# Closing layer norm of a sandwich block: aggregated variance, shift on GpSimd, residual adds split 6 to 10, running-sum products ahead of the last load

### What is the reference?

```python
def _layernorm(x, axis=-1, eps=1e-05):
    m = jnp.mean(x, axis=axis, keepdims=True)
    v = jnp.var(x, axis=axis, keepdims=True)
    return (x - m) / jnp.sqrt(v + eps)

# x: 16 x 256 tokens of 128 features, float32
x = x + _layernorm(attention(_layernorm(x)))       # fused, batch-normed qkv, causal softmax
x = x + _layernorm(moe_ffn(_layernorm(x)))         # 16 experts take 512 tokens each, plus a shared one
# in moe_ffn the experts' rows are scatter-added:
#   flat_out = zeros.at[topk_idx.reshape(-1)].add(eo.reshape(-1, d));  out = flat_out + shared
```

### What does the change do?

The mean and variance of each tile come from one `bn_aggr` per tile and one small add for each batch, in place of five small operations for each batch. GpSimd makes the shift in two small operations behind the power, in place of one on VectorE. GpSimd keeps 6 of 16 residual pairs instead of 11. TensorE makes all eight `hsum` products before it waits for the last plane, instead of four before and four between the others.

```diff
-        ON_DVE = (1, 5, 9, 13, 15)
+        ON_POOL = (0, 2, 3, 6, 7, 10)
...
-            def last_pow(n):
+            def last_shift(n):
                 lo, hi = LAST[n]
                 pool.wait_ge(fin_var, n + 1)
                 nc.gpsimd.tensor_tensor(fin_rstd[:, lo:hi], fin_veps[:, lo:hi], neg_half[:, 0:hi - lo],
                                         ALU.pow).then_inc(fin_pow, 1)
+                nc.gpsimd.tensor_scalar(fin_minus[:, lo:hi], fin_mv[:, lo:hi, 0], -1.0, None, ALU.mult).then_inc(fin_pow, 1)
+                pool.wait_ge(fin_pow, 2 * n + 2)
+                nc.gpsimd.tensor_tensor(fin_less[:, lo:hi], fin_minus[:, lo:hi], fin_rstd[:, lo:hi],
+                                        ALU.mult).then_inc(fin_shift, 1)
...
-                    if p not in ON_DVE:
+                    if p in ON_POOL:
...
-            last_pow(0)
+            last_shift(0)
             for n in range(1, len(LAST)):
-                last_pow(n)
+                last_shift(n)
                 last_adds(n - 1)
-            last_adds(len(LAST) - 1)
...
-            for b in range(4):
+            for b in range(8):
                 sum_before(b)
             for i, (lo, hi) in enumerate(LAST_LOADS):
                 pe.wait_ge(sum_loaded[i], 16)
                 for b in range(lo // 4, hi // 4):
                     nc.tensor.matmul(bank[b][:, :], ident[:, :], arrived[(NPL - 1) % 2][:, 4 * b:4 * b + 4, :],
                                      start=False, stop=True).then_inc(summed, 1)
-                    if b + 4 < 8:
-                        sum_before(b + 4)
...
-                made = hi + SMALL * n
-                dve.wait_ge(fin_step, made)
-                nc.vector.tensor_tensor(fin_sums[:, lo:hi, :], fin_stat[:, lo:hi, 1:3], fin_stat[:, lo:hi, 4:6],
-                                        ALU.add).then_inc(fin_step, 1)
...
-                nc.vector.scalar_tensor_tensor(out=fin_less[:, lo:hi], in0=fin_sums[:, lo:hi, 0], scalar=-0.5,
-                                               in1=fin_rstd[:, lo:hi], op0=ALU.mult, op1=ALU.mult).then_inc(fin_shift, 1)
+                dve.wait_ge(fin_step, lo + hi)
+                for i in range(lo, hi):
+                    nc.vector.bn_aggr(fin_mv[:, i, :], fin_stat[:, i, :]).then_inc(fin_step, 1)
+                dve.wait_ge(fin_step, 2 * hi)
+                nc.vector.tensor_scalar(fin_veps[:, lo:hi], fin_mv[:, lo:hi, 1], EPS, None, ALU.add).then_inc(fin_var, 1)
...
-            last_stats(*LAST[0])
-            last_var(0)
-            for n in range(1, len(LAST)):
-                lo, hi = LAST[n]
-                last_stats(lo, lo + 3)
-                last_shift(n - 1)
-                last_stats(lo + 3, hi)
+            for n in range(len(LAST)):
+                last_stats(n)
+                last_var(n)
                 if n >= 2:
                     last_add(n - 2)
-                last_var(n)
-            last_shift(len(LAST) - 1)
             for n in range(len(LAST) - 2, len(LAST)):
                 last_add(n)
```

More of the change, by code:

```diff
@@ L182, in build @@
         fin_stat = sb("fin_stat", [P, NT, 6])
[L183 to L186, removed]
+        fin_mv = sb("fin_mv", [P, NT, 2])
+        fin_minus = sb("fin_minus", [P, NT])
         fin_veps = sb("fin_veps", [P, NT])
@@ L473, in _ @@
             for g in range(NG):
-                on_dve = sum(p < 2 * g + 2 for p in ON_DVE)
-                sp.wait_ge(fin_ready_pool, 2 * g + 2 - on_dve)
-                need(sp, fin_ready_dve, on_dve)
+                on_pool = sum(p < 2 * g + 2 for p in ON_POOL)
+                sp.wait_ge(fin_ready_pool, on_pool)
+                need(sp, fin_ready_dve, 2 * g + 2 - on_pool)
                 sp.dma_start(out_v[:, 4 * g:4 * g + 4, :], x_sb[:, 4 * g:4 * g + 4, :]).then_inc(stored, 16)
@@ L1587, in _, with last_stats @@
                         add_plane(m, seg)
-            SMALL = 4
-            def last_stats(lo, hi):
+            def last_stats(n):
+                lo, hi = LAST[n]
                 for i in range(lo, hi):
@@ L1599, in last_var @@
                 lo, hi = LAST[n]
-                made = hi + SMALL * n
-                dve.wait_ge(fin_step, made)
-                nc.vector.tensor_tensor(fin_sums[:, lo:hi, :], fin_stat[:, lo:hi, 1:3], fin_stat[:, lo:hi, 4:6],
-                                        ALU.add).then_inc(fin_step, 1)
[L1604 to L1616, removed]
-                lo, hi = LAST[n]
-                dve.wait_ge(fin_pow, n + 1)
-                nc.vector.scalar_tensor_tensor(out=fin_less[:, lo:hi], in0=fin_sums[:, lo:hi, 0], scalar=-0.5,
-                                               in1=fin_rstd[:, lo:hi], op0=ALU.mult, op1=ALU.mult).then_inc(fin_shift, 1)
+                dve.wait_ge(fin_step, lo + hi)
[3 more added lines that the diff above has]
+                nc.vector.tensor_scalar(fin_veps[:, lo:hi], fin_mv[:, lo:hi, 1], EPS, None, ALU.add).then_inc(fin_var, 1)
             def last_add(n):
                 lo, hi = LAST[n]
-                for p in ON_DVE:
-                    if lo <= 2 * p < hi:
+                for p in range(lo // 2, hi // 2):
+                    if p not in ON_POOL:
                         dve.wait_ge(fin_normed, 2 * p + 2)
```

### Where does the old version spend its time?

One profiled execution on the slowest core, in us unless ns is written; L12 is line 12 of the kernel. 1 busy time (PEld: TensorE's weight loads), 2 busy tenths in 40 slices (PEclk: granted clock), 3 DMA queues, 4 the chain that ended last, 5 costly groups with the idle time before them and its releaser, 6 DMA issues.

```text
span 401.3 us, 6449 instructions
## 1 busy us (share of the span) xinstructions
PE 313.0 (78%) x1843; PEld 218.1 (54%) x1843; DVE 253.8 (63%) x743; ACT 168.0 (42%) x416; POOL 265.0 (66%) x316
## 2 busy tenths in 40 slices
PE   3979699995679998289999998866996789815820
PEld 1967588884535665156666775543664546602300
DVE  5844376665786667656667666762884657574573
ACT  2743577763347786034344443321442232100163
POOL 4436687878333344277787787687878788785274
PEclk9998999997589999589999999995999969976975
DMA  8600023332489996044545596856658464728524
GB/s 238 215 28 27 27 86 102 118 105 79 89 226 400 403 405 272 7 113 148 155 132 127 181 276 181 278 152 236 119 186 265 107 228 60 256 26 239 205 78 131
DMA packets 47277, 67.29 MB, mean 168 GB/s; under 512 B 12624, under 2 KB 33104, under 8 KB 47248
## 3 DMA queue, kind: packets, MB, share of 16 engines
q1 hardware_dynamic: 39200, 57.16, 42.0%
q0 software_dynamic: 7680, 8.92, 11.0%
q10 hardware_dynamic: 368, 0.86, 0.7%
HBM read 37.30 MB, written 25.43 MB: 156 GB/s over the span
## 4 chain that ended last, share of the span: by engine, by line
PE 32%; POOL 30%; issue 13%; DVE 11%; DMA 8%; ACT 3%; POOLq 1%; SPq 1%; ACTq 0%; DVEq 0%
POOL ffn_plane L644 15%; POOL xg L624 8%; PE bank L961 4%; PE bank L859 4%; PE bank L881 3%; PE bank L884 3%; DMA ffn_plane<-eo,place 3%; PE bank L937 2%; PE bank L939 2%; PE bank L938 2%; DMA x_sb<-in_x 2%; DMA xg<-token_table,idx 2%; POOL fin_rstd L665 1%; POOL rstd L598 1%; PE bank L726 1%
## 5 line engine op out<-in xcount | busy, mean ns | idle before, releaser
L644 POOL DMA_INDIRECT ffn_plane<-eo,place x64 | 89.9, 1405 | 20.7 <-issue 18.9
L624 POOL DMA_INDIRECT xg<-token_table,idx x64 | 69.5, 1086 | 26.5 <-issue 16.5
L1151 ACT ACTIVATE gelu<-bank 128x512 f32<-128x512 f32 x64 | 38.2, 597 | 82.9 <-PE bank L939 78.3
L961 PEld LDWEIGHTS bank<-w_down,hid 128*128 128x128 f32 x512 | 59.1, 192 | 6.2 <-issue 4.9
L961 PE MATMUL bank<-w_down,hid 128*128 128x128 f32 x512 | 60.3, 276 | 1.8 <-issue 1.7
L1535 DVE TENSOR_TENSOR hid<-gelu,bank 128x512 f32<-128x512 f32 x64 | 43.9, 686 | 19.8 <-PE bank L939 19.5
L937 PE MATMUL bank<-xgT_hi,w_gu_hi 128*128 128x512 f16 x128 | 50.5, 394 | 1.5 <-DVE xgT_lo L1509 1.5
L938 PE MATMUL bank<-xgT_lo,w_gu_hi 128*128 128x512 f16 x128 | 50.4, 394 | 0.0
L939 PE MATMUL bank<-xgT_hi,w_gu_lo 128*128 128x512 f16 x128 | 50.1, 392 | 0.0
L612 POOL TENSOR_TENSOR early<-early 128x512 f32<-128x512 f32 x16 | 21.0, 1314 | 35.3 <-ACT early L1127 35.3
L1509 DVE TENSOR_TENSOR xgT_lo<-bank,xgT_hi 128x512 f16<-128x512 f32 x16 | 11.1, 691 | 26.6 <-ACT xgT_hi L1146 26.6
(11 more groups left out here) (246 smaller groups left out, 699.1 us busy)
## 6 DMA issues: line engine op xcount, KB each, us to landing
ffn_plane<-hid SPq DMA_DIRECT2D x16, 1024.0 KB, 16.3
w_gu<-in_w_experts SPq DMA_DIRECT2D x16, 512.0 KB, 4.1
xT<-ffn_plane SPq DMA_DIRECT2D x16, 512.0 KB, 6.1
early<-ffn_plane SPq DMA_DIRECT2D x14, 512.0 KB, 6.5
w_down<-in_w_experts SPq DMA_DIRECT2D x16, 256.0 KB, 2.9
x_sb<-in_x SPq DMA_DIRECT2D x8, 256.0 KB, 5.1
xT_now<-xT SPq DMA_DIRECT2D x16, 128.0 KB, 2.0
token_table<-xr SPq DMA_DIRECT2D x16, 128.0 KB, 1.9
```

The source lines that it names most:

```text
L624: nc.gpsimd.indirect_dma_start(out=xg[:, k, t, :], out_offset=None, in_=table[:, :], in_offset=bass.IndirectOffsetOnAxis(ap=idx[:, n, t:t ...
L644: nc.gpsimd.indirect_dma_start(out=planes[plane_of(n)][:, :], out_offset=bass.IndirectOffsetOnAxis(ap=place[:, n, t:t + 1], axis=0), in_=e ...
L961: last = nc.tensor.matmul(made, hid[:, k, c, t * P:(t + 1) * P], w_down[:, k, c * P:(c + 1) * P], start=c == 0, stop=c == IC - 1)
L1151: nc.scalar.activation(gelu[:, c % 2, :], bank[2 + c % 2][:, :], ACT.Gelu, scale=1.0 / W_UP).then_inc(gelu_done, 1)
```

### How fast was the old version?

| | |
|---|---|
| time, median of 3 runs | 403.56 us (402.25 to 403.62) |
| profiled execution, its own time | 403.5 us |
| span of that profile | 401.3 us |
| busy share PE / DVE / POOL / ACT | 78% / 63% / 66% / 42% |
| ACT L1175, `scale*x+shift`, 32 tiles | 11.7 us busy |
| ACT L1175, start of the first and of the last batch | 377.10 and 394.46 |
| last piece of the chain of waits, DVE add L1628 | starts at 396.00, takes 0.99 |

### What did the forecast say?

The last 25 us were taken as bound by a VectorE-GpSimd loop, 4.64 us a turn. Turns of some 3.7 us, against a start 1.5 us late, gave about 2.6 us off 403.5: 401.0 us, range 399.6 to 402.8.

### What happened to the run time?

The kernel now needs 1.0% less time.

The changed kernel took 399.3 us (median of 10 executions, 395.4 to 401.7) beside 403.07 us of the kernel before (10 executions). The ratio is 0.9897, interval 0.9863 to 0.9931: 4.2 us less (1.03% of 403.56), with the interval 2.8 to 5.5 us. The forecast was 401.0 us, 2.6 us less, range 399.6 to 402.8.

The account below looks back on a forecast made before the run.

Parts of the forecast that it names:

- That step of the prediction: Last 25 us, loop of VectorE and GpSimd: opened, eight tiles take some 3.7 us in series on GpSimd, not 4.64.
- The shift's two small operations: On GpSimd behind the power: about 0.2 us each with a hand-over, estimated at 0.55 us together.
- The turn of 4.4 us: Way to no gain: shift operations cost 0.5 us each, GpSimd's and VectorE's adds hold each other up; time 403.4 us.
- The later start: TensorE, before the last plane: four more banks cost 3.4 us, so the first closing product starts about 374.5, 1.5 us late.
- The store behind it is the same: End of the kernel, behind VectorE's last add (near 394.3 instead of 397.0): the store there stays unchanged.
- 4.2 us to the last add: First closing product at about 374.5, VectorE's last add ending near 394.3 instead of 397.0, with no GpSimd add at the end.

Follow-up runs that it names:

- old split: Changed kernel with GpSimd keeping 11 of the 16 residual pairs, as before, and the shift left on GpSimd; ratio to the kernel before 0.9946 (0.99 to 0.9993).

### Why was the forecast right in direction and too small?

**The measured outcome and its main cause.** The kernel became 4.2 us faster (ratio 0.9897, interval 2.8 to 5.5 us) because VectorE no longer stands in each turn of the last layer norm. Before, each batch (a turn) needed VectorE for the variance, GpSimd for the power and VectorE again for the shift before VectorE could finish the next batch's statistics. With the shift put back on VectorE alone, and all else as changed, the kernel took 0.9997 of the time before (interval 0.9957 to 1.0037): nothing was left. From the first statistics to the last residual add the trace has 22.8 us before, 18.4 us changed and 22.1 us with the shift put back.

**That step of the prediction held.** It said that turns of 4.64 us would become some 3.7 us, bounded by GpSimd. Measured between GpSimd's powers over eight tiles: 2.96, 3.9 and 3.8 us, from 4.32 and 4.64 us before (the forecast took the longer one for all). In the changed kernel the chain of waits from 378.78 us on is GpSimd's; up to there it is VectorE's statistics and aggregates, which the forecast had not named as a bound. From TensorE's first closing product (the first product of the last plane, which completes a bank) to the last batch of ScalarE, 17.5 us were forecast (374.5 to 392.0) and 17.50 measured (370.70 to 388.20); so close a match of a sum of rounded terms is partly luck. To the last add it was to take 19.8 us (374.5 to 394.3); it took 19.5 (370.70 to 390.17), from 24.0 before (373.01 to 396.99).

**The shift's two small operations held too.** 0.55 us together were forecast; 0.27 and 0.21 us with 0.07 us between were measured. The turn of 4.4 us, which the prediction named as the way to no gain, did not come. That GpSimd and VectorE hold each other up did, in small: with VectorE's adds beside it, GpSimd's power took 1.77 and 1.80 us on the chain instead of 1.66.

**The split of the adds is the second part of the cause.** With eleven pairs left on GpSimd and the shift there too, the ratio was 0.9946 (interval 0.99 to 0.9993), by its middle about half of the gain. The trace is clearer than the ratio: the last add ended 1.95 us later after the first statistics, and the end 1.1 us later again behind it. GpSimd is the new bound, and each pair on it is 0.7 to 0.8 us of a turn. The move of the shift pays in full only together with fewer adds there; without the move, fewer adds pay nothing (the 0.9997 above has only six pairs on GpSimd).

**The later start was of the right size and not a constant.** With all products of the running sum made first, the first closing product was to start 1.5 us late. In two executions it was 1.2 and 2.3 us (first running-sum product to first closing product 8.34 and 9.50 us, 7.18 before). TensorE no longer waits for the load there, which had cost it 1.95 us idle before. The difference between the two is the clock: in the one, TensorE ran at half of full clock (1.2 GHz) for some 3 us of products, in the other for 5. The Trainium skill, TensorE: Matmul & The Clock Gate, Part 1: The HAM clock gate, has the clock cut after idleness and restored once the array has been busy. The trace agrees, with 0.50 granted after 10.05 and 16.05 us idle, and 1.00 later. With the old order of products alone restored, the start came 1.0 to 2.2 us sooner and the rest took 1.7 us more: this part of the change is worth about nothing.

**The step that failed: "The store behind it is the same".** The prediction took the 4.3 us behind the last add to be the store's and left them in place. They went to 3.4 and 3.5 us. Before, it was not the store that ended the program but GpSimd, by its drain, the DRAIN instruction with which each engine closes the program. The closing drains of the kernel before, and then of the changed one (columns: queue, operation, count, durations in ns, start):

```profile
L98 POOLq DRAIN  x1: 5734/5734/5734, 395.3 to 395.3; - x1
...
L98 SPq DRAIN  x1: 7/7/7, 399.7 to 399.7; - x1
L98 SPq EVENT_SEMAPHORE  x1: 17/17/17, 401.2 to 401.2; - x1
```

```profile
L98 POOLq DRAIN  x1: 5486/5486/5486, 387.9 to 387.9; - x1
...
L98 SPq DRAIN  x1: 7/7/7, 393.4 to 393.4; - x1
L98 SPq EVENT_SEMAPHORE  x1: 17/17/17, 393.6 to 393.6; - x1
```

Before, SyncE had seen its stores land at 399.7 us and waited 1.5 us more. GpSimd's last add had ended at 396.71 us and its drain at 401.0 (395.3 plus 5.7). In the changed kernel GpSimd's last add ends at 389.07 us, its drain at 393.4, and SyncE is through at 393.4 too: neither waits. The store was not the same either: SyncE was through 2.7 us after the last add before and 3.2 us after it in the changed kernel, so that 0.5 us of the 1.5 was lost again; why is not shown. Moving only the very last pair of adds from VectorE back to GpSimd cost 1.5 us in the trace (first statistics to end 23.34 us against 21.85): 0.35 us because that add ended later, and 1.15 us behind it, with GpSimd's drain ending 1.4 us after SyncE was through. So taking the last adds off GpSimd took 0.9 us off the end, and the forecast had none.

**The sum, with this term.** Forecast: 1.5 us late, less 4.2 us to the last add, 0 behind it, 2.7 us in all. Measured from TensorE's first product: 1.2 or 2.3 us late, less 4.5, less 0.9 or 0.8, which is 4.2 us in one profile and 3.1 in the other. What the forecast lacked is 0.85 us at the end and 0.35 us between the start of ScalarE's last batch and the last add (1.97 us where 2.3 were forecast): VectorE's last add took 0.43 us with no add of GpSimd beside it, 0.99 us before, beside these:

```profile
393.69 3.02 POOL L674 TENSOR_TENSOR x_sb<-x_sb,xn 128x256 f32<-128x256 f32 x4
```

With both, the sum of 401.0 us would have been 399.8 us; 399.3 us was measured. What stands between the mean of these two profiles, 3.6 us, and the 4.2 us of the timing lies inside the interval of the ratio (2.8 to 5.5 us), and no run here splits it further.

**The aggregates and the layout have no share that could be seen.** With the variance in five small operations the changed kernel had a ratio of 0.9861 (0.9811 to 0.991). The change also lays out the small tiles in SBUF anew, and the part ahead of the last layer norm was 3.5 us shorter in the first profile of the changed kernel; in the second it was 0.5 us longer than before. That is scatter between executions. The kernel with the shift put back has the new layout too, and was no faster than the one before.

### What carries over to other kernels?

Where two engines hand a small result back and forth in each turn, look at what the first does with the answer: if only a third engine needs it, let the second engine finish it, and then take from the second the work that others can do. Look at the closing drains before counting on a tail: here GpSimd's held the end of the program 1.5 us longer than the store, so check which engine's drain ends last, and keep the last work off it. And read a gain from intervals between marks in the trace when single executions scatter more than the gain.

### What did the runs show of the hardware?

- GpSimd's closing drain ends 4.3 us after its last add in all eight profiles: before, changed, old split, shift back on VectorE and last pair on GpSimd have the last add end at 396.71, 389.07, 399.11, 399.08 and 393.30 us and the drain at 401.0, 393.4, 403.5, 403.4 and 397.6 us, and the other three lie the same way (394.25 and 398.6, 392.45 and 396.8, 394.98 and 399.3). VectorE's closing drain ended within 0.1 us of its last add (389.8 plus 0.47 for an add that ended at 390.17). The Trainium skill, VectorE: DVE Perf Modes, The DRAIN you can't avoid, gives about 12 ns, on all five engines, for the drains that the runtime puts before and behind a kernel. The drains here carry a line of the kernel itself (L98) and are not shown to be the same: SyncE's takes 7 ns, GpSimd's 5,486 ns. What GpSimd does in these 4.3 us is not shown.
- In the kernel before, a VectorE shift of one and the same shape (128x4) took 0.16 us alone (at 376.90 us) and 0.68 us when GpSimd's add had started 0.06 us earlier (at 393.75). The shift at 380.95 us (128x8) also took 0.68 us and ended 0.02 us after the GpSimd add beside it (380.89, 0.72 us). The Trainium skill, SBUF — State Buffer, Who interferes with whom, says that a VectorE instruction with two SBUF inputs contends with a GpSimd instruction that reads SBUF, for ports that are locked exclusively. This trace agrees. Statistics read from PSUM were not held up: in the same kernel, five took 1.07 us beside GpSimd's adds (at 385.89 us) and 1.07 us with GpSimd free but for the first 0.06 us (at 381.55).
- The small add of the changed kernel has one SBUF input and yet took 0.68 us on the chain at 378.04, when a GpSimd add had started at 377.96, against 0.17 us with none running. No run here isolates that.
